# O^T transposed between the two projections of latent attention, with O at the end of a step

**Profile.** One profiled execution on the slowest core, in us unless ns is written; L12 is line 12 of the kernel. 1 busy time (PEld: TensorE's weight loads), 2 busy tenths in 40 slices (PEclk: granted clock), 3 DMA queues, 4 the chain that ended last, 5 costly groups with the idle time before them and its releaser, 6 DMA issues.

```text
span 1420.3 us, 52077 instructions
## 1 busy us (share of the span) xinstructions
PE 1234.2 (87%) x19272; PEld 821.1 (58%) x19272; DVE 1200.0 (84%) x3130; ACT 991.2 (70%) x1912; POOL 800.6 (56%) x1252
## 2 busy tenths in 40 slices
PE   4889888884899999999999999986999969888897
PEld 2566666663677777777777777763455433333333
DVE  3899999984799999998888888881787779999999
ACT  2888888884688888888888888873445435555555
POOL 3788888852256666654444444444333236666666
PEclk9999999996799999999999999998999979999999
DMA  7200000000000000000000000000000000000000
GB/s 165 67 3 3 3 3 3 3 3 1 2 3 3 3 2 3 3 6 14 18 17 13 17 17 13 17 3 1 1 0 0 0 3 17 17 15 17 17 17 19
DMA packets 25697, 18.80 MB, mean 13 GB/s; under 512 B 3889, under 2 KB 22817, under 8 KB 25505
## 3 DMA queue, kind: packets, MB, share of 16 engines
q1 hardware_dynamic: 25504, 16.00, 4.3%
HBM read 11.80 MB, written 4.19 MB: 11 GB/s over the span
## 4 chain that ended last, share of the span: by engine, by line
PE 36%; DVE 23%; issue 21%; POOL 11%; ACT 6%; DVEq 1%; POOLq 1%; SPq 0%; ACTq 0%; DMA 0%
DVE V L1267 6%; PE B L225 5%; PE SS L966 4%; PE B L988 4%; DVE negm L729 3%; PE PB L567 3%; PE PB L254 2%; PE PB L286 2%; DVE V L1237 2%; ACT QKT L717 2%; PE B L549 2%; POOL r L867 2%; POOL rstdc L824 2%; PE PB L289 2%; PE B L278 2%
## 5 line engine op out<-in xcount | busy, mean ns | idle before, releaser
L729 DVE TENSOR_REDUCE negm<-SS 128x8 bf16<-128x1024 f32 (+1 forms) x256 | 302.1, 1180 | 39.1 <-PE SS L506 37.2
L859 POOL TENSOR_TENSOR r<-r,mvc 128x256 f32<-128x256 f32 x64 | 39.2, 613 | 209.2 <-DVE mvc L811 209.2
L514 PE MATMUL SS<-mT,sel 32*128 32x128 bf16 (+1 forms) x2048 | 151.6, 223 | 0.9 <-ACT T L648 0.9
L518 PE MATMUL SS<-QKT 32*128 32x128 f16 (+1 forms) x2048 | 144.2, 216 | 0.0
L1191 PE MATMUL SS<-w_e,P 128*128 128x512 f32 x256 | 121.5, 619 | 16.3 <-DVE V L1267 15.2
L1224 POOL TENSOR_TENSOR P<-P 128x512 f32<-128x512 f32 x64 | 82.1, 1283 | 86.1 <-ACT P L1208 86.1
L506 PE MATMUL SS<-QKT 32*128 32x128 f16 (+1 forms) x2048 | 101.9, 216 | 17.9 <-DVE negm L729 10.0
L518 PEld LDWEIGHTS SS<-QKT 32*128 32x128 f16 (+1 forms) x2048 | 110.1, 111 | 0.2
L514 PEld LDWEIGHTS SS<-mT,sel 32*128 32x128 bf16 (+1 forms) x2048 | 106.6, 110 | 2.0 <-ACT T L648 1.6
L506 PEld LDWEIGHTS SS<-QKT 32*128 32x128 f16 x2048 | 72.4, 93 | 46.6 <-DVE negm L729 30.1
L1191 PEld LDWEIGHTS SS<-w_e,P 128*128 128x128 f32 x256 | 47.4, 195 | 86.7 <-issue 49.8
(11 more groups left out here) (221 smaller groups left out, 3825.7 us busy)
## 6 DMA issues: line engine op xcount, KB each, us to landing
out_dram<-O SPq DMA_DIRECT2D x64, 64.0 KB, 1.5
cx<-in_ctx SPq DMA_DIRECT2D x32, 120.0 KB, 2.1
mask_rows<-in_mask_Bx1xS2x_bk SPq DMA_DIRECT2D x1, 960.0 KB, 12.3
w_f<-in_L_xattn_ffW SPq DMA_DIRECT2D x2, 256.0 KB, 3.4
X<-in_x SPq DMA_DIRECT2D x1, 256.0 KB, 2.9
gb<-in_L_xattn_g SPq DMA_DIRECT2D x3, 64.0 KB, 5.4
gb<-in_L_xattn_b SPq DMA_DIRECT2D x3, 64.0 KB, 6.1
id<-in_c_ident SPq DMA_DIRECT2D x1, 64.0 KB, 2.4
```

The source lines that it names most:

```text
L514: pe.matmul(SS[0:nkt, 2 + j % 2, h, :], sel[r, NG * bt + h, 0:nkt], mT[r, :], start=True, stop=False)
L518: mm = pe.matmul(SS[0:nkt, 2 + j % 2, h, :], QKT[r, p, bt, 1, h, 0:nkt], QKT[r, p, bt, 0, h, :], start=False, stop=True)
L729: v.tensor_reduce(negm[:, 2 * u:2 * u + 2, NG * b:NG * b + NG], SS[:, 0:2, :, 0:nk], AX, ALU.max, negate=True).then_inc(pa["max"].sem, 1)
```

**Timings so far.**

- median of 3 runs: 1428.86 us (1423.69 to 1429.07)
- profiled execution: 1422.12 us
- its span: 1420.3 us
- granted clock of TensorE, 60 to 230 us: 1.00
- busy from 100 to 140 us (40 us): TensorE 35.82, VectorE 37.61, ScalarE 33.47, GpSimd 35.27 us

**Task.**

```python
x = x + attn(layernorm(x))                        # the stage of the change
x = x + xattn(layernorm(x), ctx, mask)
x = x + moe(layernorm(x))

def attn(x):                                      # 16 heads of 8, rotary part of 4
    c_q, c_kv = x @ W_DQ, x @ W_DKV
    Q = concat([c_q @ W_UQ, rope(c_q @ W_QR)])
    K = concat([c_kv @ W_UK, rope(x @ W_KR)])     # per head
    V = c_kv @ W_UV
    scores = where(causal, clip(Q @ K.T, -80, 80), -inf)
    return softmax(scores / sqrt(12)) @ V @ W_O   # heads side by side
```

**Modification.** The O transposes of TensorE move from the step after the values to the end of the step of the values, between the projection of the second sequence and that of the first. VectorE's reciprocal and product that make O move from the middle of the next step to the end of this one, so they stand ahead of the next rotation. ScalarE splits the second pair of exponentials and puts the copy of OT between the two.

```diff
@@ -229,12 +229,6 @@
 
             if soft is not None:
                 scores(0)
-            if outp is not None:
-                pe.wait_ge(m["OT"].sem, m["OT"].at(2 * outp + 2))
-                for c in range(4):
-                    mm = pe.transpose(B2[:, c * 128:(c + 1) * 128],
-                                      OT[:, c // 2, c % 2 * 128:(c % 2 + 1) * 128], id32[:])
-                mm.then_inc(m["OTt"].sem, 1)
             if proj is not None:
                 pe.wait_ge(m["took"].sem, m["took"].at(g - 2))
                 pe.wait_ge(m["xn"].sem, m["xn"].at(proj + 1))
@@ -284,6 +278,13 @@
                 if split is not None:
                     pe.wait_ge(m["qB"].sem, m["qB"].at(split + 1))
                 pe.matmul(PB[:, 1, 0:MEND], xnT[:, 1, :], w_mla[:], start=True, stop=True)
+            if vals is not None:
+                pe.wait_ge(m["OT"].sem, m["OT"].at(2 * vals + 2))
+                for c in range(4):
+                    mm = pe.transpose(B2[:, c * 128:(c + 1) * 128],
+                                      OT[:, c // 2, c % 2 * 128:(c % 2 + 1) * 128], id32[:])
+                mm.then_inc(m["OTt"].sem, 1)
+            if proj is not None:
                 if split is not None:
                     pe.wait_ge(m["k2"].sem, m["k2"].at(split + 1))
                 pe.matmul(PB[:, 0, 0:MEND], xnT[:, 0, :], w_mla[:], start=True, stop=True
@@ -292,11 +293,11 @@
         def act_mla(act, g, norm, proj, split, soft, vals, outp):
             m = mla
 
-            def exps(b):
+            def exps(b, halves=(0, 1)):
                 s = soft
                 act.wait_ge(m["ST"].sem, m["ST"].at(2 * s + b + 1))
                 act.wait_ge(m["PV"].sem, m["PV"].at(2 * s - 2))
-                for u in range(2):
+                for u in halves:
                     act.activation(PP[s % 2][:, b, 2 * u:2 * u + 2].rearrange("k j g q -> k (j g q)"),
                                    SS[:, 2 * u:2 * u + 2].rearrange("k j g q -> k (j g q)"),
                                    ACT.Exp, scale=SCALE_MLA).then_inc(m["exp"].sem, 1)
@@ -344,9 +345,11 @@
                 act.activation(mQKT[:, s % 2, :, 2].rearrange("r b g k -> r b (g k)"),
                                B0h.rearrange("r b g k -> r b (g k)"), ACT.Copy).then_inc(m["k2"].sem, 1)
             if soft is not None:
-                exps(1)
+                exps(1, (0,))
             if vals is not None:
                 take(1)
+            if soft is not None:
+                exps(1, (1,))
 
         def dve_mla(v, g, norm, proj, split, soft, vals, outp):
             m = mla
@@ -376,17 +379,6 @@
                 for b in range(2):
                     ins = v.bn_stats(st6[:, b, :], X[:, 2 * s + b, :])
                 ins.then_inc(m["stats"].sem, 1)
-            if outp is not None:
-                s = outp
-                v.wait_ge(m["OTt"].sem, m["OTt"].at(s + 1))
-                v.wait_ge(m["O"].sem, m["O"].at(s))
-                ot = B2[:].rearrange("t (h r) -> t h r", r=16)
-                v.reciprocal(rden[:], ot[:, :, DH]).then_inc(m["rden"].sem, 1)
-                v.wait_ge(m["rden"].sem, m["rden"].at(s + 1))
-                v.wait_ge(m["xo_ps"].sem, m["xo_ps"].at(g + 2))
-                v.tensor_tensor(O[:].rearrange("t b (h d) -> t (b h) d", d=DH), ot[:, :, 0:DH],
-                                rden[:].unsqueeze(2).broadcast_to([128, 2 * H, DH]), ALU.mult
-                                ).then_inc(m["O"].sem, 1)
             if norm is not None:
                 s = norm
                 v.wait_ge(m["stats"].sem, m["stats"].at(s + 1))
@@ -418,6 +410,17 @@
                 v.wait_ge(m["wo"].sem, m["wo"].at(s + 1))
                 v.tensor_tensor(X[:, 2 * s:2 * s + 2, :], B3[:, 0:256].rearrange("t (b d) -> t b d", b=2),
                                 X[:, 2 * s:2 * s + 2, :], ALU.add).then_inc(m["took"].sem, 1)
+            if vals is not None:
+                s = vals
+                v.wait_ge(m["OTt"].sem, m["OTt"].at(s + 1))
+                v.wait_ge(m["O"].sem, m["O"].at(s))
+                ot = B2[:].rearrange("t (h r) -> t h r", r=16)
+                v.reciprocal(rden[:], ot[:, :, DH]).then_inc(m["rden"].sem, 1)
+                v.wait_ge(m["rden"].sem, m["rden"].at(s + 1))
+                v.wait_ge(m["xo_ps"].sem, m["xo_ps"].at(g + 3))
+                v.tensor_tensor(O[:].rearrange("t b (h d) -> t (b h) d", d=DH), ot[:, :, 0:DH],
+                                rden[:].unsqueeze(2).broadcast_to([128, 2 * H, DH]), ALU.mult
+                                ).then_inc(m["O"].sem, 1)
 
         def pool_mla(po, g, norm, proj, split, soft, vals, outp):
             m = mla
```

**Outcome.** New time over old: 1.0253, so slower.

| | before | after |
|---|---|---|
| median, us | 1428.96 (1423.69 to 1429.30) | 1463.69 (1460.28 to 1467.77) |
| ratio, with its 95% interval | | 1.0253 (1.0218 to 1.0289) |
| span of the profiled execution, us | 1420.3 | 1462.0 |
| last residual add of latent attention starts at, us | 331.3 | 368.1 |

The kernel became 2.5% slower. Nearly all of it is in latent attention: of the 41.7 us between the two profiled spans, 36.8 us are lost by the time its last residual add starts, and what follows takes 1089.0 us before and 1093.9 us after.

A forecast was written before the change was run, and what follows sets the result against it. A loop in TensorE's order through projections, rotation, values(0), q and k transposes and output projection bounds latent attention. Per step -0.5 + 0.62 + 0.07, about +0.2 us, over 32 steps +6 us: 1435 us, range 1424 to 1443.

The forecast's parts named there:

- What bounds the stage: Steady latent attention: a loop in TensorE's order sets the 9.22 us step, and values(0) waits for O, which arrives last.
- The gain: ScalarE's copy at L332, behind the q and k transposes, can start at most 0.5 us earlier after the rotation.
- The cost of the O transposes on the loop: O transposes between the two projections make the last projection and the rotation 0.6 to 0.65 us later; 0.62 in the sum.
- The wait for OT: Ahead of the O transposes: the split exponentials let OT be ready in time, so no wait is added.
- The reciprocal and product ahead of the rotation: On VectorE, 0.36 + 0.42 us, about as long as the second projection (0.77 us); adds 0 to 0.1 us.
- The sum: One latent attention step: -0.5 + 0.62 + 0.07, about +0.2 us; over 32 steps +6 us, 1435 us against 1428.86.

**Why the prediction fell short.**

The main cause of the 2.5%: with O taken out of the middle of VectorE's step, its third clip (the limiting and masking of a quarter of a pair's exponentials) starts earlier after the rotation of the rotary columns (1.61 us behind it, it was 2.04) and thereby 0.03 us ahead of GpSimd's second low subtraction (the one that leaves the low half of the rotary columns of k). The subtraction is then held up by the clip and takes 1437 ns instead of 403, in every step, and TensorE's transposes of q and k wait for it. Holding the clip until that subtraction is done brought the changed kernel from 1463.69 to 1430.82 us; delaying GpSimd in the old kernel by two small copies until it met the same clip cost 2.4% by itself (1459.34 us). The prediction held slower the likeliest by a hair (0.43 against 0.42 for the same); that it came so was luck, by a mechanism that the prediction did not have.

Point by point:

- What bounds the stage. The prediction named a loop through the projections, the rotation, the values, the q and k transposes and the output projection, and said that values(0), the pass for a pair's first sequence, really waits for O. That held: with O early, it starts 0.25 us after the rotation, where it was 1.49.
- The gain. The prediction said that ScalarE's copy behind the q and k transposes could start at most 0.5 us earlier after the rotation, because GpSimd's low part is ready 2.05 us behind the rotation, and put the whole 0.5 us into its sum. This step failed. It took GpSimd's duration from the old trace as if it did not depend on what VectorE does at that moment. In the changed kernel the transposes start 3.23 us after the rotation ends, and the copy 4.32 us after it, where it was 3.61: 0.71 us later instead of 0.5 earlier. The gain was there to have: with the clip held back, the copy starts 3.28 us after the rotation, 0.33 us earlier than in the old kernel.
- The cost of the O transposes on the loop, forecast at 0.62 us a step. From the start of that copy to the end of the next rotation it is 6.05 us, where it was 5.61: 0.44 us. The transposes take 0.60 us by their records, but from the start of the first projection to the end of the second it takes 2.22 us instead of 1.79. Timelines before (L286, L289, L370) and after:

```profile
130.14 1.02 PE L286 MATMUL PB<-w_mla,XO 128*128 128x452 f32 x2
...
131.01 0.92 PE L289 MATMUL PB<-w_mla,XO 128*128 128x452 f32 x2
...
132.32 0.22 DVE L370 TENSOR_TENSOR Y<-PB,Y 128x68 f32<-128x68 f32 x1
```

```profile
129.69 1.03 PE L280 MATMUL PB<-w_mla,XO 128*128 128x452 f32 x2
...
130.56 0.60 PE L284 MATMUL B<-id,OT 128*128 128x128 f32 x4
...
130.99 0.92 PE L290 MATMUL PB<-w_mla,XO 128*128 128x452 f32 x2
...
132.31 0.22 DVE L373 TENSOR_TENSOR Y<-PB,Y 128x68 f32<-128x68 f32 x1
```

- The wait for OT, put at nothing because of the split exponentials. The weight loads of the O transposes wait for OT (0.57 us in one step), but their matmuls follow the first projection without idle time. The split alone, in the old kernel, measured 1426.38 us against 1427.26.
- The reciprocal and product ahead of the rotation, forecast at 0 to 0.1 us: in the step read O ends at 121.64, the second projection at 121.55, and the rotation starts at 121.59 by the records, so they cost next to nothing.
- The sum, forecast +0.2 us a step and 1435 us: it was 0.71 + 0.44 = 1.15 us a step. The stage ended 36.8 us later, and that 32 times 1.15 gives the same is chance: 28 steady steps make 32.2 us, five of them, in which TensorE's granted clock fell, another 5.5, and the first three steps are 0.7 us shorter than before. With O put back to the middle of VectorE's step and nothing else undone, the collision is gone and the kernel took 1432.97 us, 0.3% more than before: ScalarE's copy starts 0.28 us earlier after the rotation, the rest takes 0.44 us longer, and the step grows by 0.16 us. That is close to the +0.2 us forecast; what the prediction lacked was the collision.

The rows that could have warned stood in the old trace. GpSimd's second copy there takes 1.50 us, and its first copy, of the same shape, 0.50; the long one begins while the clip runs. The Trainium skill, SBUF — State Buffer, section "Who interferes with whom", has the rule: "A DVE instruction with two SBUF inputs contends with a GpSimd instruction that reads SBUF". Section "SBUF: two separate sides" of the same page of the Trainium skill adds that whichever comes first holds the shared ports for its whole instruction while the other is blocked. The clip reads its tile and the causal mask, both in SBUF, and the traces agree on both orders: started 0.10 us ahead of the clip (the changed kernel with O put back), the subtraction takes 0.40 us; started 0.03 us behind it (the changed kernel) or 0.10 us behind it (the old kernel with the two copies), 1.44 or 1.38.

**What to carry to other kernels.**

Before moving work on VectorE, look at which GpSimd operations run beside its instructions with two SBUF inputs, and which of them lies on the path: an operation whose mean is far above that of one of the same shape, as 1506 ns against 502 for two copies here, may be held up, and the move decides who is next. A duration in the old trace is that of an operation in its old company. Where the order of two engines' operations hangs on so little, here 0.03 us, one semaphore that lets the critical one go first can decide the outcome: it took back about 33 us, though the change with it was still no gain (ratio 1.0030).

**What the runs showed of the hardware.**

- A blocked GpSimd operation shows as busy, not as waiting: the group of the held subtraction has 33.1 us of busy time and 0.0 us of idle time before it, where 23 times 0.40 us would be 9 us. Busy shares of GpSimd therefore count time in which it is held up.
- The hold works the other way as well, at a smaller price: a clip that starts just behind a GpSimd copy of 0.50 us takes 1.54 us (kernel before) or 1.49 us (changed kernel with the clip held back) instead of 1.22.
- What the two engines lose by one meeting is not symmetric: about 1.0 us for GpSimd and about 0.3 us for VectorE, each time about 0.15 us less than what was left of the other's instruction. In the changed kernel, 1.19 us of the clip were left when the subtraction started, and it lost 1.04; in the kernel before, 0.46 us of the copy were left when the clip started, and it lost 0.32. Who started first decided which was paid, and the starts lay 0.03 to 0.10 us apart.
